# The opening stretch of a fused attention and expert kernel, with its pieces, clears and transfers dealt out anew

## The edit

Pieces: the scale of the queries goes into their weights and biases. ScalarE reads PSUM once for the first piece; VectorE takes the rest from PSUM in one instruction (bias added, first piece subtracted); ScalarE copies the second piece from the rest, and VectorE makes the third. GpSimd makes none. There are three piece buffers in place of two, and the full copy is gone. The four key slots are cleared by VectorE (slot 3), GpSimd (slot 2) and ScalarE (slots 0 and 1) at the start; GpSimd's value blocks are cleared after the first chunk's pieces. The context keys are projected, split and written ahead of the first chunk. ScalarE issues the query loads of batch 0 and the writes of chunk 1; the rest stays with SyncE in a new order, and semaphores are kept for each ring slot. The shift rows have two tiles used in turn. Chunk 3 is split by VectorE between the first and second half of pass 1's opening.

```diff
-        full = w12[:, 0:1536].rearrange("p (j t) -> p j t", j=3)
-        rest = w12[:, 1536:3072].rearrange("p (j t) -> p j t", j=3)
-        piece = [w12[:, 3072 + 2304 * i:5376 + 2304 * i].bitcast(BF16).rearrange("p (j i t) -> p j i t", j=3, i=3)
-                 for i in range(2)]
+        rest = w12[:, 0:1024].rearrange("p (n t) -> p n t", n=2)
+        piece = [w12[:, 1024 + 2304 * i:3328 + 2304 * i].bitcast(BF16).rearrange("p (j i t) -> p j i t", j=3, i=3)
+                 for i in range(3)]
         kflat = K[:].rearrange("p r h t -> p (r h t)").bitcast(F32)
         top = sb("top", [P, NP // 2, 14])
...
-        shift = sb("shift", [32 * NS, P], BF16)
+        shift = [sb("shift_a", [32 * NS, P], BF16), sb("shift_b", [32 * NS, P], BF16)]
...
+        def item(n):
+
+            if n == 0:
+                return pb(6), b_col[:, 3:4], cfull, [cpiece[:, i, :] for i in (2, 1, 0)]
+            c, j = (n - 1) // 3, (n - 1) % 3
+            return (pb(1 + j), b_col[:, j:j + 1], rest[:, n % 2, :],
+                    [piece[c % 3][:, j, i, :] for i in ((2, 1, 0) if j == 1 else (0, 1, 2))])
...
+        def load_keys(eng, b):
+            eng.wait_ge(s_pw[b // 2], 16 * 6)
+            if b == 0:
+                eng.wait_ge(s_kcw, 16)
...
             def load(b):
...
-                sp.wait_ge(s_pw[b // 2], 16 * 6)
-                if b >= 1:
-                    sp.wait_ge(s_ldq, 16 * NLQ * b)
...
             sp.wait_ge(s_or, 2)
-            one_rows_of(RING - 1)
-            sp.wait_ge(s_zero, 2)
-            one_rows_of(0)
-            write_pieces(0)
-            write_context_keys()
-            sp.wait_ge(s_init, 16)
-            sp.wait_ge(s_kcw, 16)
-            load(0)
-            for slot in (1, 2):
-                sp.wait_ge(s_zero, 2 + slot)
+            for slot in (3, 2, 0, 1):
                 one_rows_of(slot)
-            write_pieces(1)
+            sp.wait_ge(s_p3, 1)
+            sp.dma_start(kc_scr.rearrange("(i d) h t -> (d h) i t", i=3), cpiece).then_inc(s_kcw, 16)
+            write_pieces(sp, 0)
+            load_keys(sp, 0)
             load(1)
-            write_pieces(2)
             load(2)
             shifts(0, 0, 0)
-            write_pieces(3)
+            write_pieces(sp, 2)
             shifts(1, 0, 1)
             load(3)
+            write_pieces(sp, 3)
...
+            pool.memset(kflat[:, slot_k * 2:slot_k * 2 + slot_k], 0.0).then_inc(s_zero[2], 1)
             rstd_of(0)
...
-                for j in range(3):
-                    last = 0 if j == 1 else 2
-                    pool.wait_ge(s_p2b, 3 * c + j + 1)
-                    if j == 0 and c >= 2:
-                        pool.wait_ge(s_pw[c - 2], 16 * 6)
-                    pool.tensor_tensor(piece[c % 2][:, j, last, :], rest[:, j, :], piece[c % 2][:, j, 1, :],
...
+            rstd_of(1)
+            rstd_of(2)
+            pool.wait_ge(s_p3, 4)
+            pool.memset(Vcz[:], 0.0).then_inc(s_vz, 1)
...
+            act.wait_ge(s_zc, 1)
+            for slot in (0, 1):
+                slot_k = H * KW // 2
+                act.activation(kflat[:, slot_k * slot:slot_k * slot + slot_k], zero_c[:].to_broadcast([P, slot_k]),
+                               ACT.Copy).then_inc(s_zero[slot], 1)
...
+            def first_piece(n):
+                psum, bias, rest_n, pieces = item(n)
+                if n == 0:
+                    act.wait_ge(s_kcps, 1)
+                else:
+                    act.wait_ge(s_pr, 4 * ((n - 1) // 3) + (n - 1) % 3 + 1)
+                if n > 9:
+                    act.wait_ge(s_pw[0], 16 * 6)
+                act.activation(pieces[0], psum, ACT.Identity, bias=bias).then_inc(s_p1, 1)
+
+            def second_piece(n):
+                psum, bias, rest_n, pieces = item(n)
+                act.wait_ge(s_p2, n + 1)
+                act.copy(pieces[1], rest_n).then_inc(s_p2b, 1)
+
             xT_copy(0)
             act.wait_ge(s_wp, 2)
+            first_piece(0)
             for c in range(nchunk):
-                if c >= 2:
-                    act.wait_ge(s_pw[c - 2], 16 * 6)
                 for j in range(3):
-                    first, scale = (2, 1.0) if j == 1 else (0, SCALE)
-                    act.wait_ge(s_pr, 4 * c + j + 1)
-                    act.activation(piece[c % 2][:, j, first, :], pb(1 + j), ACT.Identity, bias=b_col[:, j:j + 1],
-                                   scale=scale)
-                    if c:
-                        act.wait_ge(s_p2, 3 * (c - 1) + j + 1)
-                    act.activation(full[:, j, :], pb(1 + j), ACT.Identity, bias=b_col[:, j:j + 1],
-                                   scale=scale).then_inc(s_full, 1)
+                    first_piece(3 * c + j + 1)
+                    second_piece(3 * c + j)
                     if j == 1 and c < nchunk - 1:
                         xT_copy(c + 1)
                 act.wait_ge(s_pr, 4 * c + 4)
                 act.copy(v_all[:, 2 * c:2 * c + 2].rearrange("p b k c -> p (b k c)"), pb(4)).then_inc(s_v, 1)
-                if c == 0:
-                    act.wait_ge(s_kcps, 1)
-                    act.activation(cfull, pb(6), ACT.Identity, bias=b_col[:, 3:4]).then_inc(s_kcf, 1)
+                if c == 1:
                     act.wait_ge(s_vcps, 1)
                     act.wait_ge(s_vz, 6)
                     for hh in range(2):
                         ins = act.copy(Vcz[own, :, :, 16 * hh:16 * hh + D],
                                        pb(7)[own].rearrange("p (b n d) -> p b n d", n=NP, d=D))
                     ins.then_inc(s_vc, 1)
+                    load_queries(act, 0)
+                if c == 2:
+                    write_pieces(act, 1)
+            second_piece(3 * nchunk)
 
...
-            def split(c, parts=range(3)):
-
-                for j in parts:
-                    at = 3 * c + j
-                    first = 2 if j == 1 else 0
-                    dve.wait_ge(s_full, at + 1)
-                    if c:
-                        dve.wait_ge(s_p3, at - 2)
-                    dve.tensor_tensor(rest[:, j, :], full[:, j, :], piece[c % 2][:, j, first, :],
-                                      ALU.subtract).then_inc(s_p2, 1)
-                    dve.wait_ge(s_p2, at + 1)
-                    if j == 0 and c >= 2:
-                        dve.wait_ge(s_pw[c - 2], 16 * 6)
-                    dve.tensor_copy(piece[c % 2][:, j, 1, :], rest[:, j, :]).then_inc(s_p2b, 1)
-
+            def rest_of(n):
+
+                psum, bias, rest_n, pieces = item(n)
+                dve.wait_ge(s_p1, n + 1)
+                if n >= 3:
+                    dve.wait_ge(s_p3, n - 1)
+                dve.scalar_tensor_tensor(out=rest_n, in0=psum, scalar=bias, in1=pieces[0],
+                                         op0=ALU.add, op1=ALU.subtract).then_inc(s_p2, 1)
+
+            def third_piece(n):
+                psum, bias, rest_n, pieces = item(n)
+                dve.wait_ge(s_p2b, n + 1)
+                dve.tensor_tensor(pieces[2], rest_n, pieces[1], ALU.subtract).then_inc(s_p3, 1)
+
...
+            dve.memset(kflat[:, H * KW // 2 * (RING - 1):H * KW // 2 * RING], 0.0).then_inc(s_zero[RING - 1], 1)
...
-            xhat(0)
+            dve.tensor_scalar(b_col[:, 0:3:2], b_col[:, 0:3:2], SCALE, None, ALU.mult).then_inc(s_wp, 1)
+            dve.tensor_scalar(w_q[:, 0:3:2, :], w_q[:, 0:3:2, :], SCALE, None, ALU.mult).then_inc(s_wp, 1)
             stats(1)
+            dve.wait_ge(s_wp, 2)
+            rest_of(0)
             xhat(1)
-
+            for n in range(1, 4):
...
             dve.wait_ge(s_bvs, 1)
             dve.tensor_copy(bvs_w[:], bvs[:, 0:1].to_broadcast([P, P])).then_inc(s_bvs, 1)
             stats(2)
+            third_piece(3)
+            xhat(2)
+            for n in range(4, 7):
+                rest_of(n)
...
                     if hf and j == 2:
                         shift2(hf - 1)
                 maxima(hf)
-                split(nchunk - 1, (hf,))
+                if hf == 0:
+                    for n in range(10, 13):
+                        rest_of(n)
+                        if n > 10:
+                            third_piece(n - 1)
+                    third_piece(12)
...
             transposes(0)
+            pe.wait_ge(s_ctxs, 1)
+            pe.matmul(pb(6), w_ck, ctxT, start=True, stop=True).then_inc(s_kcps, 1)
+            pe.wait_ge(s_wp, 2)
             for c in range(nchunk):
                 pe.wait_ge(s_xT, c + 1)
...
                     if c:
-                        pe.wait_ge(s_full, 3 * (c - 1) + j + 1)
+                        pe.wait_ge(s_p2, 3 * (c - 1) + j + 2)
...
```

More of the change, by code:

```diff
@@ L142, in build @@
         ones_row = sb("ones_row", [P, KW], BF16)
+        zero_c = sb("zero_c", [P, 1])
         w12 = sb("w12", [P, E * F + E * FC * C])
[L145 to L148 removed]
+        rest = w12[:, 0:1024].rearrange("p (n t) -> p n t", n=2)
+        piece = [w12[:, 1024 + 2304 * i:3328 + 2304 * i].bitcast(BF16).rearrange("p (j i t) -> p j i t", j=3, i=3)
```

(183 more changed lines are left out.)

48 lines of the change are left out of this document (2 added, 46 removed).

## The program it belongs to

```python
# 8 batches of 256 tokens, 128 channels; context of 64 tokens, 64 channels; 16 heads of 8
def _L0_xattn_ref(x, cross_input, Wk, bk, Wq, bq, Wv, bv, Wck, bck, Wcq, bcq, Wcv, bcv, Wp, bp):
    q = _heads(x @ Wq + bq)
    k = _heads(x @ Wk + bk)
    v = _heads(x @ Wv + bv)
    att = jnp.where(causal, jnp.einsum('bhqd,bhkd->bhqk', q, k) * scale, -jnp.inf)
    y = jnp.einsum('bhqk,bhkd->bhqd', jax.nn.softmax(att, axis=-1), v)
    qc = _heads(x @ Wcq + bcq)
    kc = _heads(cross_input @ Wck + bck)
    vc = _heads(cross_input @ Wcv + bcv)
    attc = jnp.einsum('bhqd,bhkd->bhqk', qc, kc) * scale
    y = y + jnp.einsum('bhqk,bhkd->bhqd', jax.nn.softmax(attc, axis=-1), vc)
    return merge_heads(y) @ Wp + bp
x = x + jnp.tanh(g_xattn[0]) * _L0_xattn_ref(_layernorm(x), ctx_512, ...)
x = x + jnp.tanh(g_ffn[0]) * _L0_ffn_ref(_layernorm(x), ...)   # 8 experts of 128-512-128, the best one for each token
```

## Baseline

| | |
|---|---|
| time, median of 3 runs | 314.01 us (313.75 to 315.06) |
| the profiled execution's own time | 313.65 us |
| its span | 311.9 us |
| PE busy | 226.5 us (73%) |
| DVE busy | 206.5 us (66%) |
| ACT busy | 142.1 us (46%) |
| POOL busy | 127.2 us (41%) |
| granted TensorE clock, mean | 0.863 of full |
| moved by transfers | 30.63 MB, mean 98 GB/s |

### Its profile

One profiled execution on the slowest core, in us unless ns is written; L12 is line 12 of the kernel. 1 busy time (PEld: TensorE's weight loads), 2 busy tenths in 40 slices (PEclk: granted clock), 3 DMA queues, 4 the chain that ended last, 5 costly groups with the idle time before them and its releaser, 6 DMA issues.

```text
span 311.9 us, 8654 instructions
## 1 busy us (share of the span) xinstructions
PE 226.5 (73%) x3119; PEld 165.8 (53%) x3119; DVE 206.5 (66%) x676; ACT 142.1 (46%) x245; POOL 127.2 (41%) x192
## 2 busy tenths in 40 slices
PE   0894465370594989999999999999652059898990
PEld 0361234250463767676666667665331049898880
DVE  2899964590771787879899898944446406676760
ACT  1547410500241455655555656477411028787750
POOL 5489670110301022513735353566446202544542
PEclk9998986556579699999999999999955559999997
DMA  6310687978274533616182001059600632333300
GB/s 184 53 24 10 199 158 184 172 186 183 65 130 87 98 78 65 114 38 135 43 141 70 2 6 38 4 162 339 182 34 35 169 90 58 79 97 82 103 21 11
DMA packets 38166, 30.63 MB, mean 98 GB/s; under 512 B 11868, under 2 KB 34209, under 8 KB 37292
## 3 DMA queue, kind: packets, MB, share of 16 engines
q1 hardware_dynamic: 36044, 26.38, 37.0%
q0 software_dynamic: 1504, 3.17, 3.1%
q10 hardware_dynamic: 576, 0.53, 0.6%
HBM read 19.91 MB, written 10.18 MB: 96 GB/s over the span
## 4 chain that ended last, share of the span: by engine, by line
PE 28%; DVE 26%; issue 14%; DMA 11%; POOL 8%; SPq 8%; ACT 2%; DVEq 2%; POOLq 0%; ACTq 0%
DVE top L852 8%; PE ps_all L1182 4%; PE ps_all L1239 4%; PE ps_all L1215 3%; PE ps_all L1399 3%; DMA probs<-xs_scr 3%; DVE probs L793 2%; PE ps_all L1408 2%; DMA q_scr<-w 2%; DVE w L805 2%; DMA xs_scr<-rcd,slot 2%; PE ps_all L1234 2%; SPq L359 2%; POOL w L503 2%; PE ps_all L1251 1%
## 5 line engine op out<-in xcount | busy, mean ns | idle before, releaser
L852 DVE TENSOR_REDUCE top<-ps_all 128x7 f32<-128x448 f32 x128 | 73.1, 617 | 20.7 <-PE ps_all L1186 19.9
L658 ACT ACTIVATE probs<-ps_all 128x896 f32<-128x896 f32 x64 | 58.6, 917 | 34.8 <-PE ps_all L1207 33.6
L1182 PE MATMUL ps_all<-K,QQ 100*64 100x128 bf16 (+3 forms) x512 | 49.1, 300 | 21.6 <-DVE top L852 8.0
L1215 PE MATMUL ps_all<-QQ,K 100*64 100x256 bf16 (+3 forms) x512 | 35.7, 248 | 10.5 <-DVE shift L872 10.5
L1182 PEld LDWEIGHTS ps_all<-K,QQ 100*64 100x64 bf16 x512 | 24.6, 126 | 32.4 <-DVE top L852 15.7
L596 POOL DMA_INDIRECT out<-probs x23 | 22.6, 983 | 40.2 <-DVE probs L1096 38.6
L1215 PEld LDWEIGHTS ps_all<-QQ,K 100*64 100x64 bf16 x512 | 21.4, 115 | 20.7 <-DVE shift L872 10.8
L1186 PE MATMUL ps_all<-causal,ident_bf 128*64 128x128 bf16 x256 | 32.3, 246 | 0.0
L1081 DVE TENSOR_TENSOR probs<-ps_all,cols 128x512 f32<-128x512 f32 x23 | 15.9, 691 | 24.4 <-PE ps_all L1399 23.9
L503 POOL TENSOR_TENSOR w<-w 128x512 bf16<-128x512 f32 x12 | 15.9, 1331 | 38.4 <-DVE w L810 38.4
L526 POOL TENSOR_TENSOR y_sb<-yn 128x128 f32<-128x128 f32 x16 | 7.3, 455 | 59.1 <-DVE yn L882 59.1
(11 more groups left out here) (171 smaller groups left out, 448.3 us busy)
## 6 DMA issues: line engine op xcount, KB each, us to landing
QQ<-q_scr SPq DMA_DIRECT2D x8, 416.0 KB
q_scr<-w SPq DMA_DIRECT2D x16, 192.0 KB, 4.2
probs<-xs_scr SPq DMA_DIRECT2D x23, 129.0 KB, 2.1
QQ<-q_scr SPq DMA_DIRECT2D x16, 128.0 KB
w<-in_w SPq DMA_DIRECT2D x1, 2048.0 KB, 9.6
k_scr<-w SPq DMA_DIRECT2D x8, 192.0 KB, 4.4
K<-k_scr SPq DMA_DIRECT2D x8, 192.0 KB
x_sb<-in_x SPq DMA_DIRECT2D x4, 256.0 KB, 4.2
```

The lines of the kernel that those rows point to most:

```text
L658: act.activation(probs[:, k, :].rearrange("p (a t) -> p a t", a=2)[:, :, 0:BW], pb(2 + 2 * (k % 2), 2).rearrange("p (a t) -> p a t", a=2)[ ...
L852: dve.tensor_reduce(top[:, j, 7 * i:7 * i + 7], pb(at[i])[:, 0:BW].rearrange("p (g k) -> p g k", k=64), AX_X, ALU.max).then_inc(s_red, 1)
L1182: pe.matmul(pb(bank)[rows, col:col + 64 * (u + 2)], q[:, 64 * u:64 * u + 64], k[:, 0:64 * (u + 2)], start=(col == 0), stop=False, skip_gro ...
L1215: pe.matmul(bank[rows, col:col + T - 64 * u], kk[:, TC + 64 * u:TC + 64 * u + 64], q[:, 64 * u:T], start=(col == 0), stop=False, skip_grou ...
```

## On the chip

New time over old: 0.943, so faster.

The changed kernel takes 295.31 us (median of 4 runs, 293.75 to 296.71) against 313.88 us before (median of 4, 313.53 to 315.06): a ratio of 0.943, 95% interval 0.9385 to 0.9476, or 18.6 us less. The profiled execution took 293.75 us, span 291.8.

The account below looks back on a forecast made before the run. The prediction took the opening stretch to be bound by a line of hand-overs ending in transfers, not by any engine. Shift rows landing near 73 instead of 99.94 save 27 us: 314 - 27 = 287 us, range 278 to 298.

Parts of the forecast that it names:

- The first write comes near 19, 11 us earlier.: Opening stretch: first chunk's projections end at 14.7, one piece step more gives a first write near 19, 11 us earlier.
- The transfers are the floor, 48.5 us of all engines.: Opening transfers, once waits go: 42.6 us of all engines plus some 6 us more to 100 set the floor.
- At nine tenths busy they last 54 us, so the shift rows land near 73.: Opening transfers from 19: 48.5 us of work lasts 54, so shift rows that landed at 99.94 land near 73.
- The same step: Shift rows that landed at 99.94: landing near 73 was claimed to take 27 us off the path.
- The third piece buffer takes away the wait for written pieces.: Opening pieces: a third buffer removes the wait for pieces to be written; no size of its own given.
- The second shift tile takes away one hand-over.: Shift rows in the opening: a second tile removes one hand-over; no size of its own given.
- The rest follows unchanged.: After the opening, DVE and TensorE run full; the change leaves that part alone, so only the 27 us count.
- The way to the other side: Opening: late chunk 1 writes, fighting queues, chunk 3's split holding TensorE; steady part 3 us later, 317 us; slower chance 0.03.

## Afterwards

### Why the prediction was right, and where its sum was off

The forecast was 287 us, 278 to 298; 295.31 us was measured. The direction and the mechanism held, and the gain is 18.6 us where 27 were worked out.

The main cause: the transfers of the opening stretch form one line, and the change lets that line begin at 19.84 in place of 30.01, because GpSimd's clears no longer stand ahead of the first chunk's third pieces. In the kernel before, given a second shift tile, moving those pieces ahead of the clears took the time from 306.75 to 296.08 us. With the changed kernel's first write alone held back to 29.86, its time rose from 295.31 to 301.77 us. (By the ratio of each to the kernel before on its own chip, the two are 9.5 and 8.5 us.) The second cause is the second shift tile: alone in the kernel before it took 313.17 us to 306.75. The traces part the gain in the same way: of the 19.0 us by which batch 1's first exponential comes earlier, 13.9 are the earlier start of batch 0's, and 5.1 are batch 0's shorter run of exponentials, in which ScalarE no longer waits for a landing before it fills the shift tile again. The two edits together reach 296.08 us without anything else of the change, and the changed kernel's 295.31 is not clearly better.

- **"The first write comes near 19, 11 us earlier."** The number came, 19.84, 10.2 us earlier, but in part by luck. The sum took it from the pieces, and the context keys' third piece, which goes first, was made by 15.4; what held its write until 19.84 was SyncE's line, with 11.68 us of issuing rows of ones ahead of it. Chunk 0's pieces were made between 16.6 and 21.0 and follow from 21.09. The cause named, GpSimd's clears ahead of the third pieces, is the one that the reordering alone confirmed, though only half of it was named: ahead of the two key clears (24.30 to 28.69) stood the clears and fills of the value blocks (19.66 to 24.39), and the reordering moved both.
- **"The transfers are the floor, 48.5 us of all engines."** The amount was right: 0.78 of the 64 us from 20 to 84 is 49.9 us, and 0.70 of 30 to 100 before is 49 us.
- **"At nine tenths busy they last 54 us, so the shift rows land near 73."** This is the term that was mis-sized. The share was 0.78, the line lasted from 19.84 to 83.68, 64 us, and the shift rows landed 10.7 us later than forecast, where the whole sum was 8.4 us off. Over like stretches the share was 0.70 to 0.82 in all eight kernels measured, the most with the first write held back (30 to 90). SyncE issues the transfers one after another, writes wait for pieces and loads for writes: with everything on that one queue the chain of waits from 21.98 to 81.15 is almost all issuing. Single issues of the query writes took 0.39 to 4.12 us there, so that this is not all time of SyncE's own; whether issuing or the engines keep the share below nine tenths is not shown. In the changed kernel SyncE also stands empty from 44.44 to 52.92, waiting for chunk 1's writes, which ScalarE issues only from 39.08 to 44.41.
- **The same step took the third shift rows' landing for the path of all that follows.** It was so only in part: ScalarE was in batch 0's exponentials until 81.42 (80.50 + 0.92) and then stood 3.13 us, so an earlier landing of these rows alone could have given some 3 us (an estimate from that wait). The rows were ready at 71.19 (70.91 + 0.28) and stood in SyncE's line until 81.01, behind loads of batch 3 and writes of chunk 3; no run put them ahead (timeline of DVE, changed kernel):

```profile
70.91 0.28 DVE L880 SCALAR_TENSOR_TENSOR shift_a<-ps_all,shift_a 32x128 bf16<-32x128 f32 x1
```

- **"The third piece buffer takes away the wait for written pieces."** It did, and no gain of it can be seen. ScalarE's 15.11 us of waiting for a landing ahead of chunk 3's pieces are gone, but TensorE still stands 5.07 us ahead of the second half of pass 1 (5.29 before), and the kernel before with two tiles and the pieces ahead of the clears took 296.08 us without the third buffer.
- **"The second shift tile takes away one hand-over."** Too little was made of it, and no term of the sum was given to it. ScalarE's waits of 17.03, 3.71 and 6.93 us for landings stood in the trace of the kernel before; alone, the second tile saves some 6 us there. Put back to one tile, the changed kernel took 298.53 us, about 3 us more, a difference that the intervals do not resolve. This partly made up for the share: batch 1's first exponential comes 0.87 us behind the landing (84.55 against 83.68) in place of 3.59 (103.53 against 99.94).
- **"The rest follows unchanged."** Right: behind the first exponential of batch 1 lie 208.4 us before and 207.2 after.
- **The way to the other side** (ScalarE issues chunk 1 late, chunk 3's split holds TensorE) happened in the trace, as SyncE's empty stretch from 44.44 to 52.92 and 5.07 us of TensorE's wait at 55.20 show. ScalarE's late issue cost nothing: with all transfers back on SyncE pass 1 began 4.1 us earlier, at 42.58, and the time was 294.39 us. What chunk 3's split costs was not tried; by the trace it is little, since SyncE came free for the first shift rows at 59.32 (57.28 + 2.04) and issued them at 60.01. Here a wait ahead of a full line was only spent in another place.

The second queue, a named part of the change, thus gave nothing as it is used here; what it would give if its writes were issued in time was not tried. The Trainium skill, page "DMA: Bandwidth & Descriptors", section "Issuing engines are not separate DMA queues", says that transfers started by different engines run on the same 16 DMA engines and that issuing from several saves only the issuing time; the run with one queue agrees (294.39 against 295.31 us).

### What to carry to other kernels

Find the one instant behind which every version takes the same time (here the first exponential of batch 1, with 207 to 209 us behind it), and price each edit by how far it moves that instant. Before rebuilding a preamble, look at what stands ahead of the first producer in its engine's own line: the clears moved behind three subtractions, and a second buffer of 64 rows, did what the whole rewrite did. Where a bound is "transfers at a share of busy time", take the share from stretches that the same queue has sustained: 0.70 over 70 us and 0.84 over 20 us of the kernel before lie on either side of the 0.78 that came, and nine tenths lies above both. Look for single buffers whose refill waits for a landing.

### What the runs showed of the hardware that was not expected

VectorE was slow beside GpSimd's clears. In the kernel before, a cast of context pieces took 4.65 us while GpSimd cleared two key slots from 24.30 to 28.69; the same cast took 0.43 us where the third pieces went ahead of the clears (timeline of DVE and of POOL, kernel before; then of DVE, kernel before with two tiles and the pieces ahead of the clears):

```profile
24.32 4.65 DVE L840 CAST probs<-probs 128x512 bf16<-128x512 f32 x1
```

```profile
24.30 4.39 POOL L474 MEMSET K<- 128x2560 f32 x2
```

```profile
25.80 0.43 DVE L845 CAST probs<-probs 128x512 bf16<-128x512 f32 x1
```

The changed kernel still pays this once: its third normalisation takes 3.26 us beside the clears of the value blocks, where the second took 1.11 (timeline of DVE, then of POOL, changed kernel):

```profile
12.81 1.11 DVE L799 TENSOR_SCALAR probs<-x_sb,mv,rstd 128x128 f32<-128x128 f32 x4
...
21.34 3.26 DVE L799 TENSOR_SCALAR probs<-x_sb,mv,rstd 128x128 f32<-128x128 f32 x4 [0.30 <-POOL rstd L474]
```

```profile
21.25 1.80 POOL L488 MEMSET Vcz<- 128x2048 f32 x1
22.99 0.95 POOL L489 MEMSET Vz<- 128x1024 f32 x1
```

The Trainium skill, page "SBUF — State Buffer", section "Terms", describes a port pair that VectorE and GpSimd share as an exclusive lock held for a whole instruction, the loser being blocked; the 4.65 us beside 4.39 us of clears agree, though the cast stood through two clears and not one.

Small transfers can hold a queue. In the changed kernel the four writes of one-rows, 40 KB each, kept SyncE for 11.68 us from 8.11, behind 256 KB of zeros written from four partitions, while the DMA engines were busy 0.28 of 8 to 20. Two of the same writes took 1.39 us at 43.46 in the kernel before, where no zeros stood ahead, and 5.14 us at 9.70, where they did; that the zeros are the reason was not tried by a run. The context keys' third piece was made at 15.4 and its write went out at 19.84.
